# First layer of a gated transformer: rows of three batches projected, routed and stored during the last batch's second attention pass

**Profiler page.** The page is one execution under the profiler, slowest core; times in us unless marked ns, Lnnn a source line. Parts: engine busy times, 40 slices in busy tenths (PEclk is TensorE's granted clock), DMA queues, the critical chain, the costliest instruction groups (busy, mean ns, idle before and its releaser), DMA issues.

```text
span 413.1 us, 6971 instructions
## 1 busy us (share of the span) xinstructions
PE 343.2 (83%) x2640; PEld 204.5 (49%) x2640; DVE 228.8 (55%) x532; ACT 193.8 (47%) x399; POOL 107.0 (26%) x183
## 2 busy tenths in 40 slices
PE   4899988989899899777599059999997359899994
PEld 2546634434334343223477037777885226665663
DVE  5695478888888888300650013322220267948865
ACT  2355127787777868795123114444433213234221
POOL 5427001125232323232307700223333120110000
PEclk9996558999999999999955559999999559999998
DMA  7779925130205000000001156442300300000000
GB/s 169 183 189 211 208 77 122 31 114 20 105 4 155 4 2 4 4 2 2 0 0 45 45 129 205 136 142 90 96 19 8 115 0 2 1 2 0 20 7 25
DMA packets 35635, 27.80 MB, mean 67 GB/s; under 512 B 5436, under 2 KB 32880, under 8 KB 35602
## 3 DMA queue, kind: packets, MB, share of 16 engines
q1 hardware_dynamic: 33718, 25.34, 24.0%
q0 software_dynamic: 1280, 1.88, 1.4%
q10 hardware_dynamic: 604, 0.14, 0.1%
HBM read 11.89 MB, written 5.26 MB: 42 GB/s over the span
## 4 chain that ended last, share of the span: by engine, by line
PE 68%; DVE 10%; ACT 7%; issue 6%; POOL 4%; DMA 3%; ACTq 1%; SPq 0%; POOLq 0%; DVEq 0%
PE psum L1348 10%; PE psum L1475 9%; PE psum L1508 6%; PE psum L1461 5%; PE psum L1295 4%; PE psum L1496 3%; PE psum L1319 3%; PE psum L1287 3%; PE psum L1439 3%; DVE nmax L981 3%; POOL rows_in L665 2%; PE psum L1360 2%; ACT ot_sb L752 2%; PE psum L1255 2%; PE psum L1231 2%
## 5 line engine op out<-in xcount | busy, mean ns | idle before, releaser
L981 DVE TENSOR_REDUCE nmax<-psum 128x2 f32<-128x1024 f32 (+2 forms) x88 | 104.1, 1216 | 26.0 <-PE psum L1295 13.7
L777 ACT ACTIVATE parts<-psum 128x512 f32<-128x512 f32 (+1 forms) x88 | 44.5, 571 | 9.3 <-PE psum L1319 8.9
L1096 DVE TENSOR_TENSOR qcat<-psum,kcat 128x320 f32<-128x320 f32 x32 | 15.7, 491 | 52.0 <-ACT kcat L825 52.0
L1475 PE MATMUL psum<-p_more,kcat 128*128 128x320 f32 x128 | 40.4, 452 | 0.7 <-DVE p_more L1087 0.7
L674 POOL DMA_INDIRECT rows_back<-qcat,back_at x24 | 22.9, 952 | 62.6 <-ACT qcat L816 57.7
L1508 PE MATMUL psum<-h_t,kcat 128*128 128x512 f32 x64 | 30.1, 596 | 0.7 <-ACT h_t L795 0.7
L1295 PE MATMUL psum<-kcat,qcat 64*128 64x512 bf16 x128 | 26.7, 417 | 4.0 <-DVE nmax L981 3.3
L825 ACT ACTIVATE kcat<-psum 128x320 f32<-128x320 f32 x32 | 14.0, 437 | 32.9 <-PE psum L1475 32.6
L1319 PE MATMUL psum<-qcat,kcat 64*128 64x256 bf16 x256 | 25.4, 278 | 3.0 <-ACT p_more L777 1.2
L1475 PEld LDWEIGHTS psum<-p_more,kcat 128*128 128x128 f32 x128 | 23.6, 199 | 8.3 <-issue 2.3
L807 ACT ACTIVATE kcat<-psum 128x512 f32<-128x512 f32 x24 | 14.3, 597 | 27.4 <-PE psum L1439 27.4
(11 more groups left out here) (208 smaller groups left out, 628.9 us busy)
## 6 DMA issues: line engine op xcount, KB each, us to landing
kcat<-parts SPq DMA_DIRECT2D x18, 192.0 KB, 4.2
qcat<-parts SPq DMA_DIRECT2D x24, 128.0 KB, 3.9
kcat<-in_L_ffn_wi_gate_dram SPq DMA_DIRECT2D x8, 256.0 KB, 2.9
kcat<-in_L_ffn_wi_up_dram SPq DMA_DIRECT2D x8, 256.0 KB, 3.4
kcat<-in_L_ffn_wo_dram SPq DMA_DIRECT2D x8, 256.0 KB, 4.2
kcat<-ones_b SPq DMA_DIRECT2D x8, 192.0 KB, 5.1
parts<-in_L_ffn_w_dram SPq DMA_DIRECT2D x3, 512.0 KB, 6.0
rows_in<-zeros SPq DMA_DIRECT2D x1, 1290.0 KB, 5.6
```

Of the source, the lines that this page charges most:

```text
L777: act.activation(p_slots[u % NPT][:, 0:w], s2_bank(s2_place[u])[:, 0:w], ACT.Exp, scale=SCALE).then_inc(p_in, 1)
L981: dve.tensor_reduce(dst[:, :, n * g:n * (g + 1)], src.rearrange("p (r q k) -> p r q k", r=PAR, q=n), AX.X, ALU.max, negate=True).then_inc( ...
L1096: dve.tensor_tensor(hh[:, e % 2, f, 0:SLOTS], bank(3 + 2 * (i % 2))[:, 0:SLOTS], sg[:, i % 2, 0:SLOTS], ALU.mult).then_inc(hh_in[0], 1)
L1475: ins = pe.matmul(bank(2 + 2 * (i % 2) + m)[:, 0:SLOTS], w_t[:, e % 2, m, f * P:(f + 1) * P], xs_t[:, e % 2, :], start=True, stop=True)
```

**Starting point.**

| | before |
|---|---|
| median of 3 runs | 411.45 us (410.72 to 412.13) |
| the profiled execution, time / span | 414.89 us / 413.1 us |
| TensorE matmul busy | 343.2 us (83%) |
| VectorE busy | 228.8 us (55%) |
| ScalarE busy | 193.8 us (47%) |
| GpSimd busy | 107.0 us (26%) |
| mean granted TensorE clock | 0.889 |

**Computes.**

```python
x = x + tanh(g_xattn[0]) * L0_xattn(layernorm(x), ctx_512, ...)  # 16 heads; per batch: causal + cross attention, then @ Wp + bp
x = x + tanh(g_ffn[0]) * L0_ffn(layernorm(x), ...)               # routed experts, below
x = x + tanh(g_xattn[1]) * L1_xattn(layernorm(x), ctx_512, ctx_512, ...)
x = x + tanh(g_ffn[1]) * L1_ffn(layernorm(x), ...)

def L0_ffn(x, gate_w, wi_gate, wi_up, wo):                       # 1024 tokens x 128, 8 experts, top 2
    router_probs = softmax(x @ gate_w.T)
    top_k_probs, top_k_idx = top_k(router_probs, 2)
    for k in range(2):
        onehot = (eid[:, None] == experts[None, :])              # eid = top_k_idx[:, k]
        pos = (cumsum(onehot, axis=0) - 1)[token, eid]           # place in the expert, in order of tokens
        valid = pos < capacity
        disp[eid, pos] += where(valid, x, 0)                     # the slots of an expert
        out += where(valid, ew * expert(disp)[eid, pos], 0)
```

**Change tried.** Tiles 0 to 5 (three batches) are handled as a first group, from inside the loop of steps: turned at step 84, projected at 86, turned again at 92, routed at 94, counted at 98. Tiles 6 and 7 follow behind the loop as a second group, whose count takes in the first six tiles. GpSimd stores the first twelve (tile, choice) pairs after the first group's slots are there, with the last `normalise` and the second group's root set among them, and then the last four. VectorE takes all copies of turned rows which ScalarE shared before; ScalarE's exponential for the weights moves behind the context copies.

```diff
+        EARLY = 3 * QT
+        EARLY_AT = dict(rows=84, project=86, turn=92, router=94, count=98)
+
         def groups_of(i):
 
-            return ((0, 2), (2, 4), (4, 8)) if i == 0 else ((0, 4), (4, 8))
+            return {0: ((0, 2), (2, 4), (4, 8)), 1: ((0, EARLY), (EARLY, 8))}.get(i, ((0, 4), (4, 8)))
 
...
-        LG_BANK = [6, 0]
+        LG_BANK = [2, 0]
+        COUNT_BANK = [3, 7]
...
-                if head % QUAD == QUAD - 1 and head >= 3 * QUAD:
+                if head % QUAD == QUAD - 1 and 3 * QUAD <= head < 3 * H + 2 * QUAD - 1:
                     normalise(head // QUAD - 3)
-            normalise(NHEAD // QUAD - 3)
-            normalise(NHEAD // QUAD - 2)
-            normalise(NHEAD // QUAD - 1)
-            rstd(1)
-
+                if head == 3 * H + 2 * QUAD - 1:
+                    normalise(NG - 6)
+                    normalise(NG - 5)
+                if head == 3 * H + 2 * QUAD + 1:
+                    normalise(NG - 4)
+                if head == 3 * H + 2 * QUAD + 3:
+                    rstd_group(1, *groups_of(1)[0])
+                if head == 3 * H + 3 * QUAD + 1:
+                    normalise(NG - 3)
+
+            def put(t, k):
+                pool.indirect_dma_start(out=rows_in[0:E * SLOTS, :],
+                                        out_offset=bass.IndirectOffsetOnAxis(ap=put_at[:, k, t:t + 1], axis=0),
+                                        in_=h_rows[:, t, :], in_offset=None, bounds_check=E * SLOTS - 1,
+                                        oob_is_err=False).then_inc(put_out, 16)
+
+            normalise(NG - 2)
             pool.wait_ge(zeroed, 16 * N_ZERO)
             pool.wait_ge(put_in, 1)
-            for t in range(NT):
+            for i in range(2 * EARLY):
+                if i == 3:
+                    normalise(NG - 1)
+                if i == 7:
+                    rstd_group(1, *groups_of(1)[1])
+                put(i // 2, i % 2)
+            pool.wait_ge(put_in, 2)
+            for t in range(EARLY, NT):
                 for k in range(2):
-                    pool.indirect_dma_start(out=rows_in[0:E * SLOTS, :],
-                                            out_offset=bass.IndirectOffsetOnAxis(ap=put_at[:, k, t:t + 1], axis=0),
-                                            in_=h_rows[:, t, :], in_offset=None, bounds_check=E * SLOTS - 1,
-                                            oob_is_err=False).then_inc(put_out, 16)
+                    put(t, k)
             pool.wait_ge(back_in, 2)
...
-            act.wait_ge(yt_full, 1)
-            act.activation(y_t[:, 0:BANK], bank(0), ACT.Copy).then_inc(yt_act, 1)
...
-            take_ht(1)
             for j in range(3):
                 take_weights(0, j)
-            weigh(0)
...
                     act.activation(dst, src.rearrange("p (t d) -> p t d", t=CT), ACT.Copy).then_inc(kv1_act, 1)
+            weigh(0)
             routed_experts()
...
+            def choose(layer, group=0, first=0, end=NT):
+
+                tiles, n = slice(first, end), end - first
+                dve.wait_ge(lg_full[layer], group + 1)
...
+            def route(group, first, end):
...
-            for s in range(NHT):
-                dve.wait_ge(x1_in, s + 1)
-                statistics(1, s, x1_sb)
-            for s in range(NHT):
-                normalise(1, s, x1_sb)
-            take_ht(1)
-            choose(0)
-            route()
+            divide(NG - 5)
+            take_rows_turned(y_t, yt_full, yt_in, ((1, 0, 0, 4), (2, 1, 4, EARLY)))
+            divide(NG - 4)
+            dve.wait_ge(xb_in, 1)
+            add_projected(1, 2, 0, 4)
+            add_projected(2, 3, 4, EARLY)
+            dve.wait_ge(gw_full, 1)
+            dve.tensor_copy(gw_t[:, :, :], bank(3)[:, 2 * P:2 * P + 2 * E].rearrange("p (l e) -> p l e", l=2))
+            dve.tensor_copy(b1_col[:, :], bank(3)[:, 2 * P + 2 * E:2 * P + 2 * E + 1]).then_inc(gw_in, 1)
+            dve.wait_ge(x1_in, 2)
+            statistics(1, 0, x1_sb)
+            normalise(1, 0, x1_sb)
+            divide(NG - 3)
+            take_rows_turned(h_t, ht_full[1], ht_dve[1], ((1, 0, 0, 4), (2, 1, 4, EARLY)))
+            choose(0, 0, 0, EARLY)
+            divide(NG - 2)
+            route(0, 0, EARLY)
+            divide(NG - 1)
+            take_rows_turned(y_t, yt_full, yt_in, ((3, 0, EARLY, NT),))
+            add_projected(3, 1, EARLY, NT)
+            dve.wait_ge(x1_in, 3)
+            statistics(1, 1, x1_sb)
+            normalise(1, 1, x1_sb)
+            take_rows_turned(h_t, ht_full[1], ht_dve[1], ((3, 0, EARLY, NT),))
+            choose(0, 1, EARLY, NT)
+            route(1, EARLY, NT)
+            weigh_routed()
             routed_experts()
...
+            def turn_rows(src, ready, full, place, first, end):
+
+                for t in range(first, end):
+                    ready(t)
+                    ins = pe.transpose(bank(place)[:, (t - first) * P:(t - first + 1) * P], src[:, t, :], ident[:, :])
+                ins.then_inc(full, 1)
+
+            def y_ready(t):
+                pe.wait_ge(y_in, H // QUAD * (t // QT + 1))
+
+            def h_ready(t):
+                pe.wait_ge(h_in[1], t + 1)
+
+            def project_rows(number, place, first, end):
+
+                pe.wait_ge(yt_in, number)
+                for t in range(first, end):
+                    ins = pe.matmul(bank(place)[:, (t - first) * P:(t - first + 1) * P], y_t[:, t * P:(t + 1) * P], w_p[:, :],
+                                    start=True, stop=True)
+                ins.then_inc(proj_full, 1)
+
+            def route_rows(taken, first, end):
+
+                pe.wait_ge(ht_dve[1], taken)
+                for t in range(first, end):
+                    ins = pe.matmul(bank(LG_BANK[0])[:, t * E:(t + 1) * E], h_t[:, t * P:(t + 1) * P], gw_t[:, 0, :],
+                                    start=True, stop=True)
+                ins.then_inc(lg_full[0], 1)
+
+            def count_rows(group, first, end):
+
+                pe.wait_ge(pick_in, group + 1)
+                n = end - first
+                dst = bank(COUNT_BANK[group])[:, 0:2 * n * E].rearrange("p (k t e) -> p k t e", k=2, t=n)
+                pe.matmul(dst, upto_b[:, :], pick_b[:, :, first:end, :], start=True, stop=False, skip_group_check=True)
+                for d in range(1, end):
+                    skip = max(d - first, 0)
+                    ins = pe.matmul(dst[:, :, skip:n, :], ones_b[:, 0:P], pick_b[:, :, first + skip - d:end - d, :],
+                                    start=False, stop=(d == end - 1), skip_group_check=True)
+                ins.then_inc(count_full, 1)
+
+            def route_early(step):
+
+                if step == EARLY_AT["rows"]:
+                    pe.wait_ge(s1_free, len(pass1))
+                    turn_rows(y_sb, y_ready, yt_full, 0, 0, 4)
+                    turn_rows(y_sb, y_ready, yt_full, 1, 4, EARLY)
+                elif step == EARLY_AT["project"]:
+                    pe.wait_ge(in_late, 16 * N_IN_LATE)
+                    for layer in range(2):
+                        pe.transpose(bank(3)[:, 2 * P + layer * E:2 * P + (layer + 1) * E], gw_rows[:, layer, :], ident[0:E, 0:E])
+                    pe.transpose(bank(3)[:, 2 * P + 2 * E:2 * P + 2 * E + 1], b1_row[:, :], ident[0:1, 0:1]).then_inc(gw_full, 1)
+                    project_rows(1, 2, 0, 4)
+                    project_rows(2, 3, 4, EARLY)
+                elif step == EARLY_AT["turn"]:
+                    turn_rows(h_sb, h_ready, ht_full[1], 0, 0, 4)
+                    turn_rows(h_sb, h_ready, ht_full[1], 1, 4, EARLY)
+                elif step == EARLY_AT["router"]:
+                    pe.wait_ge(gw_in, 1)
+                    route_rows(2, 0, EARLY)
+                elif step == EARLY_AT["count"]:
+                    count_rows(0, 0, EARLY)
+
             for step in range(STEPS * (NG + 1)):
...
                     for r in ROUNDS_AT[k]:
                         values(n - 1, r)
+                route_early(step)
             turn_values(NG - 1)
 
 
-            pe.wait_ge(in_late, 16 * N_IN_LATE)
...
+            turn_rows(y_sb, y_ready, yt_full, 0, EARLY, NT)
+            project_rows(3, 1, EARLY, NT)
...
-            transpose_h(1)
-            router(0)
+            turn_rows(h_sb, h_ready, ht_full[1], 0, EARLY, NT)
+            route_rows(3, EARLY, NT)
             for j in range(3):
                 transpose_weights(0, j)
...
-            pe.wait_ge(pick_in, 1)
-            dst = bank(7)[:, 0:2 * NT * E].rearrange("p (k t e) -> p k t e", k=2, t=NT)
-            pe.matmul(dst, upto_b[:, :], pick_b[:, :, :, :], start=True, stop=False, skip_group_check=True)
-            for d in range(1, NT):
-                ins = pe.matmul(dst[:, :, d:NT, :], ones_b[:, 0:P], pick_b[:, :, 0:NT - d, :],
-                                start=False, stop=(d == NT - 1), skip_group_check=True)
-            ins.then_inc(count_full, 1)
+            count_rows(1, EARLY, NT)
```

(78 more changed lines are left out.)

**After the run.** New time over old: 0.9753, so faster.

The kernel with the change takes 400.69 us (median of 4 runs, 399.69 to 401.92), the kernel before 411.09 us in the same comparison (4 runs, 409.95 to 412.13). The ratio is 0.9753, with a 95% interval of 0.9713 to 0.9793: 10.4 us or 2.5% faster.

What follows compares the result with a forecast made beforehand. The prediction took the context projections at the half clock, behind the second count, to become the path to the experts, starting about 10.5 us earlier: 411.45 less 10.5 gives 401.0 us, range 396.5 to 406.0.

Steps and rivals of the forecast that it cites:

- the start of the experts sets the end: Behind attention: experts start about 10.5 us earlier, at 230.5 instead of 241.02 us, and nothing behind that is changed.
- the last batch's short chain ends its count 17.6 us behind attention: After attention, last two tiles: the second count ends near 215.6 us, 2 us later than before the change.
- its scatters would let the experts start 28.5 us behind attention: Behind the second count: the last four scatters end near 222 us, their rows are loaded near 226.5 us.
- The waits behind three and four scatters: GpSimd's queue: the last batch's normalising waits behind three scatters, its reciprocal root behind four more, each 1.3 us.
- attention ends 3 us later: Attention steps with the insertions: 5 us of inserted work against 3 us of slack, with a wait or two.
- 3 us of TensorE's slack: Attention steps: idle TensorE time to absorb inserted work, 3 us, TensorE being busy 5.8 of 7.5 us.
- about 5 us of inserted work: Attention steps: projection, turns and router of three batches put into TensorE's stream, estimated at 5 us.
- the eight context projections run at the half clock, 14.2 us, and become the path: Behind the second count: projections take 14.2 us at the half clock, end near 230 us, and hold the experts.
- The sum: Whole kernel: experts about 10.5 us earlier, nothing behind changed, so 411.45 less 10.5 is 401 us.
- near 396 us if the clock stays high: Side case before the experts: the clock stays high in the shorter gap, the scatters' chain decides; no chance given.

**Why the prediction was right, and where two of its terms were off.**

**The main cause.** The kernel became 10.4 us faster, 411.09 to 400.69 us (ratio 0.9753, 0.9713 to 0.9793), because twelve of the sixteen indirect scatters of GpSimd start before the last batch is routed. They start 1.28 us apart before and after the change, and before it TensorE stood idle 13.3 us for the rows that they store. With the rest of the change kept but all scatters held back until both groups were routed, the kernel took 410.3 us (ratio to before 0.9986, 0.9950 to 1.0022), and TensorE again waited 13.0 us: the gain was gone. The early projection and routing are what makes the early scatters possible; by themselves they shortened the stretch behind attention by 6.4 us and lengthened attention by 5.3 us. On the pace, the Trainium skill, "DMA: Bandwidth & Descriptors", section "SWDGE vs HWDGE vs iDMA", says that GpSimd's cores compute the descriptors of its DMAs in software; the trace agrees in so far as each scatter keeps GpSimd busy 0.97 us.

**That the start of the experts sets the end**, and nothing behind it changes: right. From the first expert's rows to the end it is 172.1 us before and 172.8 us after, and between 172.2 and 173.4 us in the five experiments.

**That the last batch's short chain ends its count 17.6 us behind attention** (predicted 215.6 less 198): right, 17.55 us (to the start of the context projections, which follow the count). **That its scatters would let the experts start 28.5 us behind attention** (226.5 less 198): right, 28.8 us. The waits behind three and four scatters, which the prediction counted in that chain, are real but cost almost nothing, since the scatters themselves fill the time: with three scatters fewer ahead of the chain the kernel took 399.6 us, no difference that can be measured, and the queue had in all only 1.4 us of idle time to lose.

**That attention ends 3 us later: mis-sized.** It ends 5.3 us later, counted from the 13th to the 16th group's sums (18.15 to 23.45 us). The step that failed is the subtraction of 3 us of TensorE's slack from about 5 us of inserted work. Another kernel, which differed from the changed one only behind attention (its context projections were issued twice), went through these steps with the clock at 1.00 throughout. Here is this stretch in the kernel before, then in that one:

```profile
core 0: us, PE busy (x) PEld busy (x) DVE busy (x) ACT busy (x) POOL busy (x), PEclk, DMA share, GB/s
176.88:195.03 18.15, 14.36 (x200) 5.35 (x200) 0.76 (x3) 13.50 (x30) 6.00 (x16) 1.00 0.01 2
```

```profile
171.28:193.26 21.98, 18.91 (x243) 9.37 (x241) 11.10 (x60) 13.63 (x30) 6.94 (x16) 1.00 0.01 2
```

TensorE is busy 4.55 us more, near the 5 us of the estimate, but its idle time falls only from 3.79 to 3.07 us. So 0.7 us of slack was taken up and not 3 us, and attention grew by 3.8 us. The other 1.5 us of the changed kernel's 5.3 us lie in a dip of the clock, for which the prediction had no term: granted 0.50 from 191.0 to 194.4 us, where before had 1.00. Its last interval, from the 15th to the 16th group's sums, took 5.73 us, and 4.27 us in the kernel without the dip. With the inserted work issued twice, TensorE was busy 4.0 us more on it, and the two intervals in which it stands grew by 3.5 us.

**That the eight context projections run at the half clock, 14.2 us, and become the path, with the experts at 230.5: this step failed** for the profiled execution. The granted clock rose from 0.50 to 1.00 (1.2 to 2.4 GHz) 1 us after they began. TensorE had then been busy without a gap for 4.8 us, from 210.03 us on, at 1.2 GHz.

```profile
core 0: us, PE busy (x) PEld busy (x) DVE busy (x) ACT busy (x) POOL busy (x), PEclk, DMA share, GB/s
...
212.00:214.00 2.00, 2.00 (x17) 1.70 (x17) 0.69 (x5) 1.36 (x3) 1.39 (x3) 0.50 0.10 33
214.00:216.00 2.00, 2.00 (x5) 0.91 (x5) 1.12 (x7) 0.95 (x2) 0.76 (x1) 0.79 0.17 56
216.00:218.00 2.00, 2.00 (x7) 0.90 (x6) 0.00 (x0) 1.27 (x3) 1.52 (x2) 1.00 0.07 22
```

They took 7.7 us (213.85 to 221.59), TensorE then waited 3.5 us for the rows, and the scatters' chain set the start. Replacing the projections by one short matmul each left the distance from attention's end to the experts at 28.6 us against 28.8 us. But it is a near thing. In a variant that only reordered GpSimd's queue, the projections ran at 1.2 GHz throughout, 14.0 us, and TensorE waited for them and not for the rows. There the experts started 28.1 us behind attention. So which of the two chains ends last hangs on the clock that the projections get. Of the changed kernel only the fastest of its four executions has a trace. Their mean granted clocks were 0.924 (399.69 us), 0.920 (399.92 us), 0.912 (401.45 us) and 0.912 (401.92 us); whether the projections were the path in the two longer ones, as predicted, stays open.

**The sum.** Counted from the moment at which attention ended before the change, the experts were predicted 3 us later by attention and 32.5 us behind it; measured were 5.3 and 28.8 us. The two errors, 2.3 us too little and 3.7 us too much, partly cancel in the profiled execution. That 401.0 us stands so near 400.69 us is in part luck. The side case of "near 396 us if the clock stays high" did not come, although the scatters' chain decided: attention's later end took half of it.

**On the clock.** The Trainium skill, "TensorE: Matmul & The Clock Gate", section "Part 1: The HAM clock gate", says that "the default state is throttled, and activity releases the throttle". The changed kernel agrees: its clock rose behind 4.8 us of unbroken work. The kernel before does not: it was busy 20.4 of the 21 us from 207 to 228 us (7.65 + 12.72) at a granted 0.50, and the clock did not rise. Nor does the variant with the reordered queue, in which TensorE went through the same instructions in the same order as in the changed kernel, busy without a gap from 204.7 to 222.5 us at a granted 0.50. The prediction went by the kernel before, and the same work came out otherwise in the next one.

**What to carry to other kernels.**

When a queue of fixed-cost DMA issues is all that an engine waits for, start the part of it whose inputs are ready; moving the computation ahead of it alone brings nothing (410.3 us here). Work set into the instruction stream of an engine that is busy 77% in a balanced stage costs most of its length (3.5 of 4.0 us here): count no slack unless one wait is long enough to hold it. And where a hidden stretch of matmuls may run at either clock, work out both ends before naming the chain that decides.

**What the runs showed that was not expected.**

The same eight context projections took 7.7 us with the change and 7.3 us in the kernel with the inserted work doubled, but 14.0 us in the kernel before, in the one with all scatters held back and in the one with the reordered queue. Behind 4.8 us of unbroken work the clock rose in one kernel, and in 20 us of nearly unbroken work it did not in another; what tells them apart stays open. It was also not expected that twice the context projections would cost so little, 401.53 us against 400.69 us, though the experts then started 3.9 us later behind attention; and that nearly leaving them out gave 399.19 us although its trace starts the experts no sooner.
